# One Gelu and a VectorE copy in place of two Gelus in a two-stage feed-forward layer

**Trace summary.** One profiled execution on the slowest core, in us unless ns is written; L12 is line 12 of the kernel. 1 busy time (PEld: TensorE's weight loads), 2 busy tenths in 40 slices (PEclk: granted clock), 3 DMA queues, 4 the chain that ended last, 5 costly groups with the idle time before them and its releaser, 6 DMA issues. The chain is left out here.

```text
span 1089.8 us, 21547 instructions
## 1 busy us (share of the span) xinstructions
PE 984.1 (90%) x6896; PEld 864.5 (79%) x6897; DVE 686.2 (63%) x1646; ACT 564.9 (52%) x1085; POOL 373.3 (34%) x275
## 2 busy tenths in 40 slices
PE   2999897999999969999988949999999999999995
PEld 2445784787788748888876949999999999999995
DVE  4898896777777645666677615545555555645453
ACT  2788643544444424445434326646565646664562
POOL 3561941123111013444445413323323233322232
PEclk9999898999999989999999969999999999999998
DMA  9100002000000021111101454242424242422232
GB/s 262 52 1 1 1 2 77 1 0 0 0 0 0 1 84 52 64 60 60 60 26 45 153 192 116 41 127 40 122 45 124 43 117 46 120 50 38 42 49 30
DMA packets 49006, 63.78 MB, mean 59 GB/s; under 512 B 10129, under 2 KB 42002, under 8 KB 48850
## 3 DMA queue, kind: packets, MB, share of 16 engines
q0 software_dynamic: 17504, 34.87, 14.0%
q1 hardware_dynamic: 31330, 27.52, 8.4%
q10 hardware_dynamic: 144, 1.05, 0.3%
HBM read 38.65 MB, written 24.77 MB: 58 GB/s over the span
## 5 line engine op out<-in xcount | busy, mean ns | idle before, releaser
L1451 POOL DMA_INDIRECT out_rows<-y,toki x70 | 124.9, 1784 | 295.8 <-DVE y L1493 279.0
L1425 ACT ACTIVATE hideh<-PS,be 128x256 fp32r<-128x256 f32 x280 | 139.7, 499 | 153.3 <-PE PS L136 153.3
L140 DVE TENSOR_TENSOR hidel<-act32e,hideh 128x256 fp32r<-128x256 f32 x280 | 117.9, 426 | 99.7 <-ACT act32e L1427 94.3
L134 PE MATMUL PS<-xTeh,wfch 128*128 128x256 f32 x560 | 161.6, 288 | 16.7 <-ACT act32e L1427 13.9
L136 PE MATMUL PS<-xTeh,wfcl 128*128 128x256 f32 x560 | 159.9, 285 | 0.0
L135 PE MATMUL PS<-xTel,wfch 128*128 128x256 f32 x560 | 159.8, 285 | 0.0
L134 PE MATMUL PS<-wprh,hideh 128*128 128x256 f32 x560 | 159.3, 284 | 0.0
L135 PE MATMUL PS<-wprl,hideh 128*128 128x256 f32 x560 | 156.0, 279 | 0.0
L136 PE MATMUL PS<-wprh,hidel 128*128 128x256 f32 x560 | 155.9, 278 | 0.0
L1427 ACT ACTIVATE act32e<-PS,be 128x256 f32<-128x256 f32 x280 | 140.2, 501 | 24.4 <-DVE hidel L140 24.4
L134 PEld LDWEIGHTS PS<-xTeh,wfch 128*128 128x128 f32 x560 | 108.5, 194 | 19.9 <-ACT act32e L1427 15.7
(11 more groups left out here) (224 smaller groups left out, 2380.2 us busy)
## 6 DMA issues: line engine op xcount, KB each, us to landing
xr<-routed_rows SPq DMA_DIRECT2D x36, 272.0 KB, 2.7
fcraw<-in_Wfc POOLq DMA_DIRECT2D x8, 1024.0 KB, 5.4
prraw<-in_Wproj POOLq DMA_DIRECT2D x8, 1024.0 KB, 8.5
X<-in_x SPq DMA_DIRECT2D x8, 512.0 KB, 6.4
out_rows<-X SPq DMA_DIRECT2D x8, 512.0 KB, 3.2
routed_rows<-pads SPq DMA_DIRECT2D x8, 272.0 KB, 3.8
out_rows<-y,toki POOLq DMA_INDIRECT x70, 3.8
ctx<-in_ctxT SPq DMA_DIRECT2D x4, 256.0 KB
```

What stands on the lines that cost most here:

```text
L134: nc.tensor.matmul(out, wh, xh, start=first, stop=False)
L140: return eng.tensor_tensor(out, whole, high.bitcast(F32), ALU.subtract)
L1425: nc.scalar.activation(hid[0][:, j, :], PS[:, j % 4, 0:BLK], ACT.Gelu_apprx_tanh, bias=bias)
L1451: nc.gpsimd.indirect_dma_start(out=out, out_offset=bass.IndirectOffsetOnAxis(ap=toki[:, h:h + 1], axis=0), in_=y[:, h, :], in_offset=None, ...
```

**Starting point.**

- median of three runs: 1103.81 us (1099.39 to 1104.91)
- span of the profiled execution: 1089.8 us
- TensorE busy (matmul): 984.1 us, 90%
- VectorE busy: 686.2 us, 63%
- ScalarE busy: 564.9 us, 52%
- GpSimd busy: 373.3 us, 34%
- one whole Gelu of a 128x256 chunk (act32e): 501 ns mean, 280 times
- one rounded Gelu of a 128x256 chunk (hideh): 499 ns mean, 280 times
- one rounded Gelu of a 128x512 chunk (hidh): 690 ns mean, 64 times
- six matmuls of one expert chunk, start to start: 0.72 us (699.98 to 700.70)

**Task.**

```python
def new_gelu(x):
    return 0.5 * x * (1.0 + jnp.tanh(c * (x + 0.044715 * x * x * x)))

shared = new_gelu(xf @ Wfc_s + bfc_s) @ Wproj_s + bproj_s      # all 4096 tokens
for e in range(N_EXPERTS):                                     # 8 experts, 2 per token
    h = new_gelu(xf @ Wfc[e] + bfc[e]) @ Wproj[e] + bproj[e]
    routed = routed + h * gate[:, e:e + 1]
return (shared + routed).reshape(Bb, Tt, C)
```

**Patch.** In both stages ScalarE evaluates Gelu once for each chunk, whole, into `act32`. VectorE copies `act32` into `hid[0]`, which rounds it to fp32r, waits for its own copy through a new semaphore, and then makes the same subtraction as before.

```diff
--- before.py
+++ after.py
@@ -911,12 +911,12 @@
             (w_in, hn_var, hn_rstd, hn_ready, hT_psum, hT_ready, h_psum, h_ready, y_psum, x3_ready,
              l_psum, l_read, chosen, r_psum, r_read, gates_exp, slots_ready, rows_ready, hn_copied, scattered,
              bias_added, carry_ready, pads_stored, stored, s_chain, pads_zeroed, wr_split, hT_high,
-             l_ready, raw_in, e_high, e_low, lT_psum, lT_ready, ends_ready, wr_in) = phase_sems(
+             l_ready, raw_in, e_high, e_low, lT_psum, lT_ready, ends_ready, wr_in, hid_high) = phase_sems(
                 ctx, """c_w_in c_hn_var c_hn_rstd c_hn_ready c_hT_psum c_hT_ready c_h_psum c_h_ready c_y_psum
                 c_x3_ready c_l_psum c_l_read c_chosen c_r_psum c_r_read c_gates_exp c_slots_ready c_rows_ready
                 c_hn_copied c_scattered c_bias_added c_carry_ready c_pads_stored c_stored c_chain
                 c_pads_zeroed c_wr_split c_hT_high c_l_ready c_raw_in c_e_high c_e_low c_lT_psum c_lT_ready
-                c_ends_ready c_wr_in""")
+                c_ends_ready c_wr_in c_hid_high""")
             HELD = 4
             tbl = tmp("tbl", [P, 2 * E], I32)
 
@@ -1084,8 +1084,6 @@
                     def gelus(b):
                         for j in range(KH):
                             act.wait_ge(h_psum, KH * b + j + 1)
-                            nc.scalar.activation(hid[0][:, j, :], PS[:, j % 4, :], ACT.Gelu_apprx_tanh,
-                                                 bias=bfs[:, j:j + 1])
                             act.wait_ge(l_ready, KH * b + j + 1)
                             nc.scalar.activation(act32[:, j % 2, :], PS[:, j % 4, :], ACT.Gelu_apprx_tanh,
                                                  bias=bfs[:, j:j + 1]).then_inc(h_ready, 1)
@@ -1222,6 +1220,8 @@
 
                         for j in js:
                             dve.wait_ge(h_ready, KH * b + j + 1 + HELD)
+                            nc.vector.tensor_copy(hid[0][:, j, :], act32[:, j % 2, :]).then_inc(hid_high, 1)
+                            dve.wait_ge(hid_high, KH * b + j + 1)
                             low(nc.vector, hid[1][:, j, :], act32[:, j % 2, :], hid[0][:, j, :]).then_inc(l_ready, 1)
 
                     def x_low(b):
@@ -1338,9 +1338,9 @@
             toki = tm("toki", [P, 2], I32)
             y = tm("y", [P, 2, D])
             (x_psum, xT_ready, xr_free, h_psum, h_ready, y_psum, y_read, y_ready, gate_ready,
-             added, y_sent, b_in, xT_high, l_ready, be_ready) = phase_sems(c, """d_x_psum d_xT_ready d_xr_free d_h_psum
+             added, y_sent, b_in, xT_high, l_ready, be_ready, hid_high) = phase_sems(c, """d_x_psum d_xT_ready d_xr_free d_h_psum
                 d_h_ready d_y_psum d_y_read d_y_ready d_gate_ready d_added d_y_sent d_b_in
-                d_xT_high d_l_ready d_be_ready""")
+                d_xT_high d_l_ready d_be_ready d_hid_high""")
 
             def blocks_of(eng, e):
 
@@ -1422,7 +1422,6 @@
                         for j in range(KH):
                             bias = be[:, par, j:j + 1]
                             act.wait_ge(h_psum, g * KH + j + 1)
-                            nc.scalar.activation(hid[0][:, j, :], PS[:, j % 4, 0:BLK], ACT.Gelu_apprx_tanh, bias=bias)
                             act.wait_ge(l_ready, g * KH + j + 1)
                             nc.scalar.activation(act32[:, j % 2, :], PS[:, j % 4, 0:BLK], ACT.Gelu_apprx_tanh,
                                                  bias=bias).then_inc(h_ready, 1)
@@ -1476,6 +1475,8 @@
                     def one(g, e, par, i):
                         for j in range(KH):
                             dve.wait_ge(h_ready, g * KH + j + 1 + HELD)
+                            nc.vector.tensor_copy(hid[0][:, j, :], act32[:, j % 2, :]).then_inc(hid_high, 1)
+                            dve.wait_ge(hid_high, g * KH + j + 1)
                             low(nc.vector, hid[1][:, j, :], act32[:, j % 2, :], hid[0][:, j, :]).then_inc(l_ready, 1)
                         dve.wait_ge(xr_free, g + 2)
                         dve.wait_ge(y_sent, g + 1)
```

**After the run.** Run time went up by 1.1%.

The changed kernel took 1115.70 us in the median of four runs (1112.90 to 1117.61), the kernel before beside it 1103.64 us. The ratio is 1.0106 with a 95% interval of 1.0081 to 1.0132, so the change costs about 12 us (9 to 15 us).

A forecast was written before the change was run, and what follows sets the result against it. TensorE was taken as busy nearly throughout, its waits ending behind VectorE. Expert changes (6 to 12 us) and shared stage (7 us) gave 16 us at the middle, taken as 13 for overlap: 1117 us, range 1104 to 1131.

The forecast's parts named there:

- the first term: Expert stage, seven expert changes: late restart plus late eighth low part, 0.9 to 1.8 us each, about 6 to 12 us.
- ScalarE's removed work is off the path: Both stages: the 344 removed ScalarE instructions of about 0.5 to 0.7 us are off the path.
- the strongest way to a faster kernel: Expert change: act32e comes 0.36 us earlier per chunk, copy hides, restart quicker; about 1100 us; faster by over 0.5%: 0.06.
- Expert change, restart: Expert change: the copy ahead of VectorE's first subtraction delays it by 0.3 to 0.4 us.
- Expert change, second product: Expert change: VectorE takes 0.75 to 0.87 us per chunk, TensorE 0.72; second product waits 0.6 to 1.4 us longer.
- an ordinary block: Expert stage, away from expert changes: eighth low part arrives about 0.4 us before it is needed, so nothing is counted.
- Shared stage: Four copies ahead of hn per batch: of 1.6 to 2.6 us about 1 us counts, in seven batches, 7 us.
- list of two places where TensorE waits: Expert and shared stages: 13.9 us in seven waits for act32e, 8.8 us in six for hn, both behind VectorE.

**Why the prediction was right in its sum, and where it was not.**

The prediction was 1117 us, slower, with a range of 1104 to 1131; measured were 1115.70 us. It had two terms: 6 to 12 us from the seven expert changes and 7 us from the shared stage, together 16 us at the middle, of which it took 13 because some waits overlap. The measured cost is about 12 us (9 to 15 us). That the sum came so close is in part luck: the first term was about twice too large, the second came by another way than was argued, and a return of about 7 us through ScalarE was left out.

**The main cause.** In both stages the change moves work from ScalarE to VectorE, whose list TensorE waits on. With the change in the shared stage alone the kernel took 6.5 us more (0.59%), in the expert stage alone 4.3 us more (0.39%), together about what the full change cost (1.06%, 12 us). And when VectorE got the copies in the shared stage while ScalarE kept all of its work, the kernel took 13.8 us more (1.25%): VectorE's added time is what costs, and ScalarE's saved time gives part of it back. For the expert stage no run separates the two.

**ScalarE's removed work is off the path: wrong in the shared stage.** The prediction counted nothing for taking the second Gelu away. But in the shared stage VectorE often waits for ScalarE's whole Gelu (18.4 us before, 2.6 us with one Gelu), and so the removal gives back about 7 of the 13.8 us. The prediction named this as the strongest way to a faster kernel, one Gelu making the whole one come sooner so that the copy hides; it is real and does not suffice.

**Expert change, restart: right.** The prediction said that the copy delays TensorE's restart after an expert change by 0.3 to 0.4 us. TensorE's waits for the whole Gelu there (act32e) grew from 13.9 us to 16.5 us in seven, 0.37 us each. With the first two chunks of every block left as before, the kernel was as fast as before (ratio 1.0001, 0.9984 to 1.0017), and the waits were 14.2 us.

**Expert change, second product: wrong.** The prediction said that the eighth low part arrives 0.6 to 1.4 us late there and took most of the 6 to 12 us from that. The estimate of the copy, 0.3 to 0.42 us, was too high: most took 0.29 us at an expert change, a chunk took VectorE 0.66 to 0.70 us and not 0.75 to 0.87 us, and TensorE needs 0.72 us. At the change that was looked at the eighth low part was ready 0.19 us before TensorE came to it, and the trace has no wait of the second product in the expert stage. The term was sized at 9 us in the middle and measured 4.3 us (2.5 to 6.0 us). The traces show 2.6 us as wait and an expert stage of 450.2 and 450.3 us with the copies, where seven executions without them have 447.2 to 449.0 us; so the true cost is probably in the lower part of that interval. For an ordinary block the prediction read that the eighth low part is 0.4 us early; in the trace of before it is mostly about 1.3 us, and counting nothing was right.

**Shared stage: right in size, wrong in place.** The prediction took its 7 us from four copies ahead of hn. In an ordinary batch they cost nearly nothing, as they fill waits for ScalarE and GpSimd: from the residual to hn VectorE took 6.99 us in a second trace of the unchanged kernel and 7.09 us with the copies. When ScalarE kept both Gelus it took 7.74 us, so it is the Gelu taken away that makes room for them. With only those four chunks changed the kernel took 0.17% more (2 us), with only the last four 0.69% more (7.6 us). What the prediction had argued for the expert stage, that the second product waits for the last low part, happens here: TensorE waits 0.44 us at a matmul on the last chunk (wpsh), and a batch with it takes 11.9 us from the transposes to the logits' transposes where one without takes 11.0 us. The full change has two such batches, with the last four chunks alone there are three. Two batches, in which GpSimd holds VectorE up by splitting weights, do pay ahead of hn: their waits are 2.9 us where the second trace of the unchanged kernel has 2.2 us. The prediction's list of two places where TensorE waits also left one out, the restart of the first product behind ScalarE in those two batches. It stands in the first trace of the kernel before:

```profile
PE PS L134 <- ACT act L1090: 4.9, 2, 2.5
```

In the kernel after it is 2.8 us and in the second trace of the unchanged kernel 2.0 us, so it adds 0.8 us. The three together (1.8, 1.4 and 0.8 us) make about 4 of the 6.5 us; the rest is assigned to no wait.

**What the terms left out: TensorE's granted clock.** After the two long waits of the kernel after, the next matmuls run at the lower of the two clocks (1.2 and 2.4 GHz). TensorE's timeline in the kernel after, then in the unchanged kernel's second trace:

```profile
607.09 1.97 PE L1002 MATMUL PS<-ident,hn 128*128 128x128 f32 x8 [2.91 <-DVE hn L126]
...
619.32 0.41 PE L1027 MATMUL PS<-ident,lT 8*128 8x8 f32 x4
```

```profile
595.57 1.09 PE L1002 MATMUL PS<-ident,hn 128*128 128x128 f32 x8 [2.22 <-DVE hn L126]
606.55 0.41 PE L1027 MATMUL PS<-ident,lT 8*128 8x8 f32 x4
```

Eight transposes took 1.97 us in place of 1.09 us, and the way to the logits' transposes 12.23 us in place of 10.98 us: 1.25 us more for the same work. The unchanged kernel has such stretches too: in its second trace the other of its two 2.2 us waits is followed by one. Over the ten traces all nine waits for hn of 2.9 us or more were followed by a stretch at the lower clock, which made the way 1.25 to 1.6 us longer, as were four of the six of 2.2 us and none of the five of 1.7 to 2.0 us. So the change makes two waits of 2.2 us into two that are followed by it each time.

How much of the cost this is stays open. Over all runs the mean granted clock was 0.962 for the unchanged kernel and 0.958 with the shared stage changed beside it; as an estimate, span times (1 - clock) is 41.5 us and 46.7 us. But that mean also holds the part ahead of the shared stage, where nothing was changed and the clock was 0.98 in some traces and 0.96 in others, and in the shared stage itself it was 0.93 both in the kernel after and in the unchanged kernel's second trace. With chunks 0 to 3 alone changed both waits were 2.9 us long, and the mean clock was 0.960 against 0.959 for the unchanged kernel beside it.

**What to carry to other kernels.**

Before work is moved from an engine with idle time to another, look for the places where the matrix engine waits, or nearly waits, behind the receiving engine; a few short instructions there cost more than many elsewhere. In this kernel the first two of eight chunks made all of one stage's cost that the runs can see, and the last four most of the other's. A copy that filled a wait cost almost nothing, one that stood between VectorE's return and TensorE's restart was paid in full. And ask whether the relieved engine feeds the loaded one: here its saved time paid for about half of the copies' cost in the shared stage. Take a second trace of the unchanged kernel before a difference between two traces is explained: here it took away 8 us and with them a false cause, gaps on TensorE that only looked new.

**What the runs showed of the hardware.**

- A copy from float32 to fp32r on VectorE is quicker than a subtraction of the same size: 0.42 us against 0.69 us for 128x512, 0.29 us against 0.42 us for 128x256. The Trainium skill, "VectorE: DVE Perf Modes", section "The perf-mode tier table", has a float32 copy within SBUF at 2x and a two-input operation at 1x. The trace agrees in the order; for these sizes the ratios of the whole durations are 1.6 and 1.4.
- VectorE instructions that started beside a long GpSimd one here took as long as that one. VectorE's and GpSimd's timeline with one Gelu in the shared stage:

```profile
560.61 4.88 DVE L1223 CAST hidh<-act 128x512 fp32r<-128x512 f32 x1
```

```profile
560.61 4.58 POOL L140 TENSOR_TENSOR wfcl<-fcraw,wfch 128x2048 fp32r<-128x2048 f32 x1
```

  The copy otherwise takes 0.42 us. In the kernel before it was a subtraction that was held, for up to 7.68 us, beside two GpSimd operations of 2.42 and 4.59 us. The Trainium skill, "SBUF — State Buffer", section "Who interferes with whom", says of VectorE's two-port modes that whichever of the two issues first keeps the ports they share for its whole instruction. The trace agrees that the copy was held until GpSimd's operation ended (565.19, the copy 565.49); both records start at 560.61, so it does not show which issued first.
- The small bf16 rank matmuls (128x8) at the head of a batch spread over 2 to 3 us in most batches of every trace but the first of before, with gaps of 0.2 to 1.3 us in which nothing that the profile shows was waited for. The unchanged kernel has them too. What holds them was not found.
